# Target work early, score rounds in the drain of the graph layer, keys and values for two tiles at once

### What does this kernel compute?

```python
h = max(ln(x), 0); h = h @ W0                      # graph attention layer
e = leaky_relu(s1[:, None] + s2[None, :], 0.2)     # s1, s2 = h @ a1, h @ a2
x = x + elu(softmax(where(adj > 0, e, -9e15)) @ h)
hs = where(mask, ln(max(ln(x), 0)) * ln1_scale + ln1_bias, 0)   # source rows
ht = where(mask, ln(h_target) * ln1_scale + ln1_bias, 0)        # target rows
q, k, v = ht @ Wq + bq, hs @ Wk + bk, hs @ Wv + bv
ctx = softmax(where(adj != 0, q @ k.T / sqrt(32), -1e30)) @ v   # per head
ht = where(mask, ln(ht + where(mask, ctx @ Wo + bo, 0)) * ln2_scale + ln2_bias, 0)
out = x + ht + gelu(ht @ W1) @ W2
```

### Which lines change?

The single count of small loads becomes one semaphore per use; the target rows and ln1 vectors are loaded right behind x, and only bk waits for the projections. The statistics and norm of the targets go between the groups of stage A on VectorE; the queries are projected before stage B. The key and value weights are scaled on ScalarE (high parts) and VectorE (low parts), no longer on GpSimd. Rows of two tiles are turned into one bank; keys are projected for 256 columns at odd steps, values at even steps. Score rounds 0, 1 and 2 stand in steps 15 to 17 (before: 0 and 1 in steps 16 and 17), with VectorE's share in pieces around the join of the last tile.

```diff
-LEAD_ROUNDS = 5
-EARLY_ROUNDS = 2
+LEAD_ROUNDS = 4
+EARLY_ROUNDS = 3
...
-        rows_a, rows_b = sb("rows_a", [P, 2, KC, P], F32R, graph), sb("rows_b", [P, 2, KC, P], F32R, graph)
+        rows_a, rows_b = sb("rows_a", [P, KC, 2 * P], F32R, graph), sb("rows_b", [P, KC, 2 * P], F32R, graph)
...
+            load_group(0)
+            load_weight(w0, W0, w0_in)
...
+            for g in range(1, NT // XG):
+                load_group(g)
+            sp.dma_start(target_rows[:], h_target.rearrange("(t p) d -> p t d", p=P)).then_inc(target_in, 16)
+            load_row(ln1s, ln1_scale, target_in)
+            load_row(ln1b, ln1_bias, target_in)
+            load_col(node_i, nodemask, node_in)
...
+            load_weight(wk, Wk, key_value_in)
+            load_weight(wv, Wv, key_value_in)
             load_adj(0)
...
+            load_adj(1)
+            for t in range(X_SLOTS):
+                load_x(t)
+            sp.wait_ge(A_proj, PAIRS)
+            load_row(bkr, bk, bias_in)
...
-            pool.wait_ge(small_in, SMALL)
+            pool.wait_ge(node_in, 32)
             pool.tensor_scalar(node[:], node_i[:], 1, None, ALU.is_equal).then_inc(node_made, 1)
-            pool.tensor_scalar(bq_col[:], bq_col[:], -QSCALE, None, ALU.mult).then_inc(bq_scaled, 1)
-            pool.wait_ge(nodes_made, 2)
-            pool.tensor_scalar(nodes[0:2, :], node_rows_i[0:2, :], 1, None, ALU.is_equal).then_inc(nodes_made, 1)
-            for i, (w, scaled) in enumerate(((wk, straight), (wv, bent))):
-                for c in range(KC):
-                    pool.tensor_scalar(scaled[:, c, :], w[:, c, :], ln1s_col[:, c:c + 1], None, ALU.mult).then_inc(weights_scaled, 1)
...
-            key_value_weights()
             queries()
+            pool.wait_ge(query_in, 48)
+            pool.tensor_scalar(bq_col[:], bq_col[:], -QSCALE, None, ALU.mult).then_inc(bq_scaled, 1)
+            pool.wait_ge(nodes_made, 2)
+            pool.tensor_scalar(nodes[0:2, :], node_rows_i[0:2, :], 1, None, ALU.is_equal).then_inc(nodes_made, 1)
             biases()
...
+            def project_keys(p):
+                if pair(p):
+                    pe.wait_ge(E_rows_a, p + 1)
+                    pe.wait_ge(E_rows_b, p + 1)
...
+                    after(pe, E_value, p)
                     for m in range(KC):
-                        to, cols = pt[:, 1, m * P:(m + 1) * P], slice(m * P, (m + 1) * P)
-                        pe.matmul(to, k_bias[:, cols], nodes[:, here], start=True, stop=False)
+                        to, cols = pt[:, 1, m * 2 * P:(m + 1) * 2 * P], slice(m * P, (m + 1) * P)
+                        pe.matmul(to, k_bias[:, cols], nodes[:, p * 2 * P:(p + 1) * 2 * P], start=True, stop=False)
                         products = [(wk_a, rows_a), (wk_b, rows_a), (wk_a, rows_b)]
                         for i, (weight, rows) in enumerate(products):
                             for c in range(KC):
-                                pe.matmul(to, weight[:, c, cols], rows[:, t % 2, c, :], start=False, stop=(i == len(products) - 1 and c == KC - 1))
...
+                                last = pe.matmul(to, weight[:, c, cols], rows[:, c, :], start=False, stop=(i == len(products) - 1 and c == KC - 1))
+                    last.then_inc(E_k, 1)
+
+            def project_values(p):
+                if pair(p):
+                    pe.wait_ge(E_key, p + 1)
+                    for k in range(2):
+                        to, here = pt[:, 1, k * D:(k + 1) * D], slice(k * P, (k + 1) * P)
+                        pe.matmul(to, nodes[:, (2 * p + k) * P:(2 * p + k + 1) * P], v_bias[:], start=True, stop=False)
+                        products = [(rows_a, wv_a), (rows_a, wv_b), (rows_b, wv_a)]
+                        for i, (rows, weight) in enumerate(products):
+                            for c in range(KC):
+                                last = pe.matmul(to, rows[:, c, here], weight[:, c, :], start=False, stop=(i == len(products) - 1 and c == KC - 1))
+                    last.then_inc(E_v, 1)
...
             turn_biases()
+            turn_targets()
+            project_queries()
...
-                project_rows(s - 2)
-                if s == -1:
-                    turn_targets()
-                    project_queries()
-                if s >= NT:
-                    score_round(s - NT)
+                if s % 2:
+                    project_keys((s - 3) // 2)
+                else:
+                    project_values((s - 4) // 2)
+                if s >= NT - 1:
+                    score_round(s - (NT - 1))
+            project_values(PAIRS - 1)
...
+            def low_key_value_weights():
+
+                for n, (w, high, low) in enumerate(((wk, wk_a, wk_b), (wv, wv_a, wv_b))):
+                    for c in range(KC):
+                        dve.wait_ge(W_high, 2 * c + n + 1)
+                        dve.scalar_tensor_tensor(out=low[:, c, :], in0=w[:, c, :], scalar=ln1s_col[:, c:c + 1], in1=high[:, c, :].bitcast(F32),
+                                                 op0=ALU.mult, op1=ALU.subtract).then_inc(W_low, 1)
...
             x_stats(0)
-            x_stats(1)
             x_normed(0)
             attention_weights()
-            x_stats(2)
+            x_stats(1)
             x_normed(1)
-            x_stats(3)
-            x_normed(2)
             take_pair(0)
             take_pair(1)
+            x_stats(2)
+            target_stats()
+            x_normed(2)
+            take_pair(2)
+            take_pair(3)
+            x_stats(3)
+            target_normed()
             x_normed(3)
-            for p in range(2, PAIRS):
-                take_pair(p)
-            target_stats()
+            take_pair(4)
+            take_pair(5)
+            mask_edges(0)
+            take_pair(6)
+            take_pair(7)
 
             for s in B_STEPS:
                 mask_scores(s + 2)
+                if s == -2:
+                    low_key_value_weights()
                 low_weights(s, 0)
-                low_rows(s - 2)
+                if s % 2:
+                    low_rows((s - 3) // 2)
                 invert_total(s)
+                if s == NT:
+                    mask_and_least(0)
                 join(s - 1)
+                if s == NT:
+                    mask_and_least(1, (0,))
                 low_weights(s, 1)
-                mask_edges(s + 3)
+                if s > B_STEPS[0]:
+                    mask_edges(s + 3)
                 normalise(s - 1)
-                if s == -2:
-                    target_normed()
-                if s >= NT:
-                    mask_and_least(s - NT)
+                if s == NT:
+                    mask_and_least(1, (1,))
+                if s == NT + 1:
+                    mask_and_least(1, (2, 3))
+                    mask_and_least(2)
```

More of the change, by code:

```diff
@@ L183, in build @@
         x_loaded = [sem(f"x_loaded{i}") for i in range(X_SLOTS)]
-        w0_in, small_in, late_in, ffn_in, stored = sems("w0_in small_in late_in ffn_in stored")
+        w0_in, target_in, node_in, key_value_in, query_in, bias_in, late_in, ffn_in, stored = sems(
+            "w0_in target_in node_in key_value_in query_in bias_in late_in ffn_in stored")
         ident_zeroed, ident_made, ones_made, node_made, bq_scaled, masked, values_ready = sems(
@@ L192, in build @@
         B_mask, B_least, B_leaky, B_exp, B_T, B_a, B_b, B_av = sems("B_mask B_least B_leaky B_exp B_T B_a B_b B_av")
-        E_inv, E_straight, E_bent, E_step, E_root, E_normed, E_turned, E_rows_a, E_rows_b, E_kv, E_key, E_value = sems(
-            "E_inv E_straight E_bent E_step E_root E_normed E_turned E_rows_a E_rows_b E_kv E_key E_value")
+        E_inv, E_straight, E_bent, E_step, E_root, E_normed, E_turned, E_rows_a, E_rows_b, E_k, E_key, E_v, E_value = sems(
+            "E_inv E_straight E_bent E_step E_root E_normed E_turned E_rows_a E_rows_b E_k E_key E_v E_value")
         Q_stats, Q_var, Q_root, Q_normed, Q_affine, Q_turned, Q_copied, Q_proj, Q_whole = sems(
             "Q_stats Q_var Q_root Q_normed Q_affine Q_turned Q_copied Q_proj Q_whole")
-        W_turned, W_copied, weights_scaled, weight_parts_made, nodes_made, bias_made = sems(
-            "W_turned W_copied weights_scaled weight_parts_made nodes_made bias_made")
+        W_high, W_low, W_turned, W_copied, weight_parts_made, nodes_made, bias_made = sems(
+            "W_high W_low W_turned W_copied weight_parts_made nodes_made bias_made")
         C_qk, C_least, C_probs, C_T, C_even, C_odd, C_av, C_contextT, C_turned, C_unscaled, C_recip, C_ctx = sems(
@@ L207, in build @@
             "D_turned D_copied D_attn D_step D_base D_var D_root D_post D_total D_postT D_postcopied D_hidden D_gelu D_ff D_out D_post_parts D_hidden_parts")
-        SMALL, LATE = 13 * 16, 4 * 16
-        PREPARED, BIASED = 4, 14
+        LATE = 4 * 16
+        BIASED = 14
         def after(eng, s, value):
@@ L220, in tile, with pair @@
             return 0 <= t < NT
+        def pair(p):
```

(181 more changed lines are left out.)

### What does the profiler show before the change?

How to read it: one execution, slowest core, us unless ns; L and a number is a source line. 1 busy time by engine, 2 the same in 40 slices (tenths; PEclk the granted TensorE clock), 3 DMA queues, 4 the chain that set the end, 5 groups by cost and what they waited for, 6 DMA issues and landing times.

```text
span 381.4 us, 6750 instructions; the slowest of 8 cores (375.9 to 381.4 us)
## 1 busy us (share of the span) xinstructions
PE 309.6 (81%) x2592; PEld 273.2 (72%) x2592; DVE 256.9 (67%) x555; ACT 200.4 (53%) x310; POOL 94.4 (25%) x101
## 2 busy tenths in 40 slices
PE   0299500189899999999999999774699999999977
PEld 0189400178899999999999999651277777788766
DVE  2773682619988889999888765425677777843463
ACT  1134330058777777777777773210456676677240
POOL 5220498995000000000000000211991000000020
PEclk9999955579999999999999999955589999999989
DMA  6964033203363333333320000006000000000000
GB/s 147 267 135 156 15 110 110 110 0 126 135 184 115 123 124 125 124 113 94 103 82 15 2 0 3 0 0 222 0 2 0 3 3 2 2 2 3 0 0 29
DMA packets 14163, 26.54 MB, mean 70 GB/s; under 512 B 3762, under 2 KB 11826, under 8 KB 12082
## 3 DMA queue, kind: packets, MB, share of 16 engines
q1 hardware_dynamic: 14132, 26.11, 21.7%
HBM read 25.85 MB, written 0.26 MB: 68 GB/s over the span
## 4 chain that ended last, share of the span: by engine, by line
PE 76%; POOL 8%; DVE 6%; DMA 4%; issue 3%; ACT 2%; SPq 1%; DVEq 0%; POOLq 0%
PE pa L513 23%; PE pt L429 10%; PE pa L603 8%; PE pq L429 7%; PE pt L546 6%; PE pq L590 6%; PE pq L450 4%; DMA x_in_rows<-in_x 3%; PE pt L552 3%; PE pt L678 2%; DVE ring L953 2%; POOL straight L334 2%; PE pa L687 2%; PE pa L575 1%; POOL nodes L331 1%
## 5 line engine op out<-in xcount | busy, mean ns | idle before, releaser
L513 PE MATMUL pa<-proj_a,weight_a 128*128 128x256 f32 x256 | 75.0, 293 | 1.3 <-issue 1.3
L513 PE MATMUL pa<-proj_b,weight_a 128*128 128x256 f32 x256 | 72.3, 282 | 0.0
L513 PE MATMUL pa<-proj_a,weight_b 128*128 128x256 f32 x256 | 72.3, 282 | 0.0
L885 DVE TENSOR_TENSOR weight_b<-pq,weight_a 128x1024 fp32r<-128x1024 f32 x32 | 39.1, 1223 | 16.4 <-ACT weight_a L724 16.4
L513 PEld LDWEIGHTS pa<-proj_a,weight_a 128*128 128x128 f32 x256 | 48.9, 191 | 1.5 <-issue 1.5
L513 PEld LDWEIGHTS pa<-proj_b,weight_a 128*128 128x128 f32 x256 | 49.0, 191 | 0.0
L513 PEld LDWEIGHTS pa<-proj_a,weight_b 128*128 128x128 f32 x256 | 48.9, 191 | 0.0
L387 POOL TENSOR_TENSOR brstd<-own_var,minus_half 128x1 f32<-128x1 f32 x16 | 8.8, 551 | 142.5 <-DVE own_var L914 142.5
L953 DVE CUSTOM_DVE_ANT_0 ring<-pq,mask,least 128x512 f32<-128x512 f32 x48 | 33.2, 747 | 15.9 <-PE pq L590 15.9
L790 ACT ACTIVATE ring<-ring,least 128x1024 f32<-128x1024 f32 x32 | 37.0, 1159 | 12.1 <-DVE least L953 12.1
L876 DVE CUSTOM_DVE_ANT_0 edge<-s_row,edge_mask 128x2048 f32<-128x2048 f32 x16 | 37.8, 2363 | 0.3 <-DVE mask L866 0.2
(11 more groups left out here) (166 smaller groups left out, 592.9 us busy)
## 6 DMA issues: line engine op xcount, KB each, us to landing
adj_in<-in_adj SPq DMA_DIRECT2D x16, 1024.0 KB, 4.9
x_in_rows<-in_x SPq DMA_DIRECT2D x4, 512.0 KB, 10.1
x_tile<-in_x SPq DMA_DIRECT2D x16, 128.0 KB, 2.1
w<-in_L_gnn_W SPq DMA_DIRECT2D x2, 1024.0 KB, 7.6
w<-in_L_gnn_W SPq DMA_DIRECT2D x1, 256.0 KB, 8.0
att<-in_L_gnn_attn SPq DMA_DIRECT2D x2, 128.0 KB, 9.4
wk<-in_L_gnn_Wk SPq DMA_DIRECT2D x1, 256.0 KB
wv<-in_L_gnn_Wv SPq DMA_DIRECT2D x1, 256.0 KB
```

The lines of the kernel that those rows point to most:

```text
L513: last = pe.matmul(pa[:, t % 2, 0:D], weights[:, h, k * P:(k + 1) * P], rows[:, j, :], start=(j == 0 and i == 0), stop=(j == NT - 1 and i ...
L885: dve.tensor_tensor(weight_b[:, h, :], pq[:, h, :], weight_a[:, h, :].bitcast(F32), ALU.subtract).then_inc(B_b, 1)
```

### What were the times without the change?

| what | value |
|---|---|
| median of 3 | 383.95 us (381.24 to 383.96) |
| the profiled execution | 383.18 us; span of the slowest core 381.4 us |
| busy: PE, DVE, ACT, POOL | 309.6, 256.9, 200.4, 94.4 us |
| chain that ended last, by engine | PE 76%, POOL 8%, DVE 6%, DMA 4%, issue 3% |
| L876 DVE, edge scores masked, mean of 16 | 2363 ns |
| L732 and L738 ACT, Prelu and Exp of an edge tile, means | 1997 and 2022 ns |
| L953 DVE, one head's scores masked, mean of 48 | 747 ns |

### What was predicted before the run?

Bounds: the front's wait for the targets, a full TensorE in the graph steps, and serial score rounds in the drain. Sum: 384 - 22 (front) - 8 (steps) - 9 (drain) = 345 us, 8 in 10 between 334 and 358.

### Did it help?

Faster: a run takes 6.8% less time than it did.

| | before | after |
|---|---|---|
| median | 383.94 us (381.24 to 383.96) | 357.01 us (356.42 to 357.72) |
| span of the slowest core in the profile | 381.4 us (core 3) | 355.6 us (core 5) |
| busy: PE, DVE, ACT, POOL | 309.6, 256.9, 200.4, 94.4 us | 297.9, 255.3, 202.1, 81.5 us |
| first edge turn on TensorE | 79.4 us | 67.4 us |
| first weighing starts | 83.6 us | 76.2 us |

The ratio is 0.9316 (95% interval 0.9271 to 0.9361). The forecast was 345 us, 334 to 358; 357.01 lies inside, 1 us from its end.

A forecast was written before the change was run, and what follows sets the result against it.

The forecast's parts named there:

- The pairs: Graph steps: keys for two tiles cost one set of instructions, 0.68 us per step, 10 over fifteen steps, 8 us kept.
- the fear of VectorE's limit: Graph steps: VectorE, 89.68 busy of 100 us, comes close to its own limit, so 8 of 10 us are kept.
- counted a cost: Drain: wider last keys, late values and one more round in the full stage stand against the gain; not sized singly.
- The drain: End of kernel: two serial score rounds of 5 us each come earlier, last rows skip a 2 us mask wait; 9 us gained.
- The front: Before the first weighing: edge turns no longer wait for targets; first weighing at about 60 us, 22 us gained.
- The step of it: Front, projections: target statistics and a wait for GpSimd stretch that phase some 5 us, to about 47.
- the ramp: Front, after tile 0 is ready near 55 us: VectorE, still making tiles 1 and 2, holds first weighing to about 60.
- The rival forecast: Front and steps: late small loads hold the vector queue all 22 us, steps grow 10.1 to 11.2; 390 us, slower 0.02.

### Why was the prediction right in its direction and 12 us short?

**The main cause of the gain** is the making of keys and values for two tiles at once: with it undone the kernel took 367.87 us in place of 357.01. Two smaller causes add to it. With the early score rounds put back from three to two, in their places of before, the kernel took 364.09. The early target work with its loads and weight scaling (and VectorE's new order in stage A), without the other two, took the kernel from 382.94 to 375.01. **The main cause of the 12 us that were missing** is that new order, in which VectorE takes projected pairs (copies their scores and low parts out of PSUM) ahead of the next group's statistics and norm: with the norms put ahead of the takes again, and the target work behind the last group's statistics, the kernel took 344.93.

**The pairs** were put at 8 us: six key products of 128 columns take as long as six of 256, and TensorE is full, so a step sheds 0.68 us, 10 in all, of which 2 were given up because VectorE comes near its limit. Undoing the pairs cost 10.8 to 12.0 us, but only 6.9 of them lie within the steps (159.8 us from the first weighing to the last weighed rows in place of 153.0). At the end of the stage a step did fall by 0.72 us, from 10.11 to 9.39. In the middle it fell to 9.74, because TensorE now waits for VectorE's normalised rows, 2.9 us between 100 and 200 us; VectorE is busy 92.6 us of 100 there, up from 89.7, and TensorE 97.5, down from 100. So the fear of VectorE's limit was in place, and it took 3 us rather than 2. The other 4 to 5 us lie behind the steps, where the prediction had counted a cost; that the pairs still brought more than 8 is luck.

**The drain** (the stretch from the last weighed rows to score rounds at full pace) was put at 9 us, from two serial score rounds fewer at 5 us each and no mask of round 0 ahead of the last rows, less some costs. It gave 7.0 to 8.2. The mechanism held, the size was slightly high. Part of it is pace: in the kernel before, TensorE waited 2.9 us for VectorE between serial rounds, the granted clock was 0.50, the lower of its two levels, and a round took 2.06 to 2.10 us. Busy time by windows there (columns: us, then PE, PEld, DVE, ACT, POOL busy, PEclk, DMA share, GB/s):

```profile
250.00:260.00 10.00, 6.84 (x29) 5.07 (x29) 2.95 (x9) 0.65 (x2) 0.00 (x0) 0.50 0.19 48
```

In the changed kernel the three serial rounds took 1.20, 1.15 and 1.72 us on the profiled core; on four of the other cores two of the three still took 2.1.

**The front** was put at 22 us, and this is the term that failed: it gave 7.9. The step of it was that target statistics and a wait for GpSimd, set among the projections, would stretch that phase "some 5 us". The row of scores that every edge tile needs was complete at 60.5 in place of 42.2 us, 18 us later. The target work was hardly to blame: with only that moved later the kernel still took 355.67 us. The cause was another part of the diff, which the prediction did not price: VectorE now takes two projected pairs before it makes the statistics of the next group, so TensorE waits for normalised rows 16.3 us in place of 5.4, while VectorE then waits for TensorE. With the norms ahead of the takes again, TensorE waited 4.0 us and the kernel took 344.93 us, 10.7 less than with the target work moved alone; those two kernels differ only in where VectorE takes its first four pairs. That accounts for nearly all of the 12 us between forecast and result.

In that kernel the marks of the front come out near the forecast: the row complete at 45.3 us (47 reckoned), the first tile ready at 52.3 (55), the first weighing at 60.9 (60). That its total also meets the forecast of 345 is partly luck, since the pairs brought more than reckoned and the rounds less.

The rest of the front went as reckoned up to the first tile: 6.8 us from the complete row to the end of the first tile's Exp (60.5 to 67.3), 6.3 by the prediction's figures (2.3 for masking, 4.0 for Prelu and Exp). Behind it the ramp was longer: from the first edge turn at 67.4 to the first weighing at 76.2 us, 8.8 us where 5 were allowed. VectorE worked nearly without a gap from 60.5 to 76.1 us, on the masks and scores of tiles 0 to 2 and, among them, on the low parts of the key and value weights that the change moved to it. Timeline of VectorE:

```profile
62.75 1.21 DVE L963 SCALAR_TENSOR_TENSOR wk_b<-wk,ln1s_col,wk_a 128x256 fp32r<-128x256 f32 x2
63.89 1.01 DVE L963 SCALAR_TENSOR_TENSOR wv_b<-wv,ln1s_col,wv_a 128x256 fp32r<-128x256 f32 x2
...
72.66 2.29 DVE L906 CUSTOM_DVE_ANT_0 edge<-s_row,edge_mask 128x2048 f32<-128x2048 f32 x1
...
74.88 1.22 DVE L915 TENSOR_TENSOR weight_b<-pq,weight_a 128x1024 fp32r<-128x1024 f32 x1
```

Those low parts, 2.1 us, stand in the chain of waits and were not priced; no run moved them, so what they cost is open.

**The rival forecast**, 390 us with the front lost to late loads and VectorE's steps grown to 11.2 us, did not happen: no wait for a load shows on TensorE in stage A, and the steps fell.

The granted clock shows the idling of stage A. Busy time by windows of the changed kernel (columns as above):

```profile
20.00:40.00 20.00, 12.50 (x47) 10.15 (x46) 9.36 (x35) 4.30 (x8) 1.05 (x2) 0.83 0.62 171
40.00:60.00 20.00, 15.16 (x66) 12.13 (x67) 10.28 (x16) 4.70 (x9) 11.16 (x8) 0.74 0.04 7
```

and of the kernel with VectorE's norms ahead of its takes again:

```profile
20.00:40.00 20.00, 18.98 (x101) 16.35 (x99) 14.71 (x38) 6.57 (x12) 11.56 (x9) 1.00 0.58 171
```

With TensorE waiting between groups, the mean clock fell to 0.83 and 0.74, between its levels of 1.2 and 2.4 GHz; from 29 to 31 us, right behind 5 us without a product, it was 0.50, the lower level. Sixteen projections took 5.61 us in that group and 5.87 in the next, where the kernel before needed 3.49 at clock 1.00 (chain of waits before):

```profile
26.68 3.49 PE pq L450 x16
```

So the order cost twice, in waits and in pace.

### What carries over to other kernels?

Where two engines feed each other, the work that feeds the other engine its next group belongs ahead of taking back this group's results; in this case that swap in VectorE's order was worth 10.7 us, in a change that had cleared 34 us of waiting for the targets. When a diff moves a dozen lines of one engine's order, price every move, not only the one that the change is named for. And a product of 128 columns that costs as much as one of 256 (six of them 0.67 and 0.72 us here) is worth pairing where TensorE is full, as far as the engine that feeds it can keep up.

### What was not expected of the hardware?

In two places GpSimd held VectorE up for as long as its own instructions ran. In the kernel with VectorE's norms put ahead of its takes again, VectorE's mask of the first adjacency tile took 3.89 us from 36.07 on; the same operation takes 1.22 us in the changed kernel, with GpSimd idle. GpSimd's conversion of the node mask, 2 partitions of 2048 values, ran from 33.51 for 5.37 us, to 38.88; the mask ended 1.08 us after that. Timelines of that kernel, first VectorE, then GpSimd:

```profile
36.07 3.89 DVE L894 TENSOR_SCALAR edge_mask<-adj_in 128x2048 bf16<-128x2048 int32 x1
...
33.51 5.37 POOL L385 TENSOR_SCALAR nodes<-node_rows_i 2x2048 fp32r<-2x2048 int32 x1
```

Likewise four normalisations in the changed kernel took 4.14 us (from 42.63), 1.38 elsewhere, beside three target operations of GpSimd. The Trainium skill says it in "SBUF — State Buffer", section "Who interferes with whom": a VectorE instruction in a two-port mode contends with GpSimd, whoever issues first has the shared pair of ports for the whole instruction, and the other blocks. The trace agrees in the time: the mask's excess of 2.7 us is the rest of GpSimd's instruction, 38.88 less 36.07, within 0.2 us; in which mode the mask ran, no trace here shows. No run here moved that conversion away, so what it costs the kernel stays open.
